# Four drains of GpSimd at other places in a graph network layer

## The chip, the cores and the metric

The kernel runs on one core of a Trainium2 chip. The metric is the device time of one execution in microseconds (us). The core's engines are TensorE (PE in the profile; its weight loads PEld), VectorE (DVE), ScalarE (ACT), GpSimd (POOL) and SyncE (SP); "POOLq" is the instruction sequencer of POOL. Before the change the median of three runs is 772.03 us (771.48 to 772.25).

## What is computed

One layer of a graph network with a residual: 100,000 nodes with 128 features, 25,000 edges with 64 features. `dst` is sorted.

```python
h = jnp.maximum(_layernorm(x, axis=-1), 0.0)
# _L0_gnn_ref(h, edge_index, edge_attr, ...):
m_in = jnp.concatenate([x[row], edge_attr], axis=1)          # x is h here
h = jax.nn.relu(m_in @ msg_w1 + msg_b1)
messages = h @ msg_w2 + msg_b2
aggregated = jax.ops.segment_sum(messages, col, num_segments=x.shape[0])
u_in = jnp.concatenate([x, aggregated], axis=1)
u = jax.nn.relu(u_in @ upd_w1 + upd_b1)
updated_x = u @ upd_w2 + upd_b2
# and at the end
x = x + updated_x
```

## The kernel before

The work is cut into 49 groups (`G`, the last is `LAST` = 48). A group is 2048 nodes, read as one tile of 128 partitions x 16 rows, and 512 edges, as 128 x 4 rows. Every node is computed as if it had no edges, and its row is stored by SyncE. Beside that, the edges of the group are computed: the rows of the source nodes and of the destination nodes are gathered from `x`, the messages are summed along runs of equal destination, and for the last edge of each run the whole updated row of the destination node is computed. That row is then scattered over the one that SyncE stored.

Gathers and scatters are indirect DMAs, which GpSimd issues, four to a helper call. `first_gather` (line 409, 16 DMAs) fetches groups 0 and 1, `gather` (line 505) all others, into a ring of eight buffers (`RE`): `xs` for the source rows, `xd` for the destination rows. `scatter` (line 510) writes the rows of `xd` to the output.

GpSimd's order is written out by hand. After a few fills it waits for `s_first` and runs the first gathers, then the gathers of groups 2 and 3, and then the loop over the turns g = 0 to 48. Turn g gathers group g + 4 (`EDGE_AHEAD`; so turns 45 to 48 gather nothing) and scatters group g - 1. Before a gather into a used buffer it waits for its last reader and its last scatter (`s_ye`, `s_scat`, `s_keep`), before a scatter for the edge sum of that group on DVE (`v_oute`, line 911) and for SyncE's store of the nodes (`s_store`, line 534). At the end of turns 47 and 48 stands `pool.drain()` (line 537). Behind the loop GpSimd waits until all scatters so far have landed (line 539), skips a branch for edges that could not be scattered before (line 541), waits for the last edge sum and the last store, scatters group 48 and waits until that has landed.

A drain is an instruction of GpSimd's sequencer; what stands behind it on GpSimd is issued when it is over.

DVE needs the gathered rows of group g + 1 during group g, for their statistics (line 724). PE, ACT and DVE work through the groups in the same order, each at its own pace by semaphores. SyncE loads and stores the node tiles.

Of the kernel before, what the change touches and what calls it, by code (L numbers as in the profile page):

```python
# [6 lines left out]
def bass_preln_gnn(  # L7
# [46 lines left out]
    LAST = G - 1  # L54
# [27 lines left out]
    with ctx:  # L82
# [308 lines left out]
        def _(pool):  # L391
# [15 lines left out]
            def first_gather(n, t, g, landed_sem):  # L407
                for c in range(C):
                    pool.indirect_dma_start(t[:, c, :], None, x,  # L409
                                            bass.IndirectOffsetOnAxis(first_idx[:, n, g, c:c + 1], 0)).then_inc(landed_sem, 16)  # L410

            pool.wait_ge(s_first, 1)
            first_gather(0, xs[0], 0, s_xs0)
            first_gather(1, xd[0], 0, s_src[0])
# [88 lines left out]
            def gather(n, t, g):  # L503
                for c in range(C):
                    pool.indirect_dma_start(t[:, c, :], None, x,  # L505
                                            bass.IndirectOffsetOnAxis(in_idx[:, g, n, c:c + 1], 0)).then_inc(s_src[g % RE], 16)

            def scatter(g, table):
                for c in range(C):
                    pool.indirect_dma_start(out, bass.IndirectOffsetOnAxis(table[:, g, c:c + 1], 0), xd[g % RE][:, c, :], None,  # L510
                                            bounds_check=NODES - 1, oob_is_err=False).then_inc(s_scat[g % RE], 16)
# [6 lines left out]
            for g in range(G):  # L518
                n, old = g + EDGE_AHEAD, g + EDGE_AHEAD - RE
                if n < G:  # L520
                    if old >= 0:
                        pool.wait_ge(s_ye, 2 * old + 1)
                    gather(0, xs[n % RE], n)
                    if old >= 0:
                        pool.wait_ge(s_scat[n % RE], 16 * C * (old // RE + 1))
                        pool.wait_ge(s_keep[n % RE], 16 * (old // RE + 1))
                    gather(1, xd[n % RE], n)
                if g == 1:
                    pool.wait_ge(s_idx, 2)
                    pool.wait_ge(s_late_flag, 1)  # L530
                    late = pool.value_load(flags[0:1, 1:2])
                if g > 0:
                    pool.wait_ge(v_oute, g)
                    pool.wait_ge(s_store[(g - 1) % R], 16 * ((g - 1) // R + 1))
                    scatter(g - 1, row_idx)
                if g >= LAST - 1:
                    pool.drain()
            for k in range(RE):
                pool.wait_ge(s_scat[k], 16 * C * (LAST // RE))
# [546 lines left out]
```

## Time and profile before

| | |
|---|---|
| median of the runs | 772.03 us (771.48 to 772.25) |
| the profiled execution: its time | 771.94 us |
| its span, first to last instruction | 769.9 us |
| PE busy | 740.0 us, 96% |
| DVE busy | 702.4 us, 91% |
| ACT busy | 693.3 us, 90% |
| POOL busy | 573.3 us, 74% |
| chain that ended last | PE 61%, POOL 25%, issue 10% |

All rows come from one profiled execution. Times are us from the start of the span. A gap that the profile puts down to "issue" is one for which it shows no wait; instructions of a sequencer, such as a drain, are not counted as busy, and what happens in one can stand as such a gap. A share of busy time is a mean over the run, and does not tell whether the time in between could have been used.

### The profile page before, as it was taken

Reading aid. Unit: us, or ns where it says so; the run is one execution under the profiler, and the core shown is the slowest. Engines: PE = TensorE matmul, PEld = TensorE weight load, DVE = VectorE, ACT = ScalarE, POOL = GpSimd, SP = SyncE. Lnnn points to the kernel's source line nnn. Section 1 sums busy time; section 2 is a strip of 40 time slices with the busy share of each in tenths; the row PEclk is TensorE's granted clock in tenths of the full one; section 3 lists DMA queues with packets and bytes.
Section 4 is the critical chain, followed back from the end, with each engine's and each line's share of the span. In section 5 each row is a group of like instructions: output and inputs, shape, how many; then the busy total and the mean of one; then the engine's idle time right before and its main releaser. Section 6 shows DMA issues by size and latency. Waiting matters only on the chain.

```text
span 769.9 us, 15252 instructions
## 1 busy us (share of the span) xinstructions
PE 740.0 (96%) x4242; PEld 541.7 (70%) x4242; DVE 702.4 (91%) x2579; ACT 693.3 (90%) x1537; POOL 573.3 (74%) x599
## 2 busy tenths in 40 slices
PE   2899999999999999999999999999999999999992
PEld 2677777777777777767776777777677777777772
DVE  6799999999999999999999999999999999999961
ACT  4799999999999999999999999999999999999991
POOL 6777777777777777777777777777777777777754
PEclk9999999999999999999999999999999999999996
DMA  6567666765766776677577666757666765776531
GB/s 194 190 206 233 231 188 238 229 215 207 236 234 196 246 241 208 215 231 238 197 252 243 201 229 215 252 193 249 243 202 235 243 221 204 241 243 199 186 136 66
DMA packets 75263, 166.01 MB, mean 216 GB/s; under 512 B 39405, under 2 KB 46853, under 8 KB 62765
## 3 DMA queue, kind: packets, MB, share of 16 engines
q1 hardware_dynamic: 54924, 128.53, 47.7%
q0 software_dynamic: 18816, 36.12, 16.4%
q10 hardware_dynamic: 1440, 0.40, 0.3%
q8 instruction: 35, 0.57, 0.3%
q14 instruction: 48, 0.39, 0.2%
HBM read 90.59 MB, written 76.86 MB: 217 GB/s over the span
## 4 chain that ended last, share of the span: by engine, by line
PE 61%; POOL 25%; issue 10%; DVE 2%; DMA 1%; POOLq 1%; ACT 0%; SPq 0%; DVEq 0%
PE bP L954 15%; PE bO L967 15%; PE bT L945 11%; POOL out_dram L510 9%; POOL xs L505 7%; POOL xd L505 7%; PE bP L1009 4%; PE bE L967 4%; PE bP L1012 4%; PE bM L1028 3%; PE bM L1026 3%; POOL xs L409 1%; POOL xd L409 1%; PE bM L945 1%; PE bE L961 1%
## 5 line engine op out<-in xcount | busy, mean ns | idle before, releaser
L510 POOL DMA_INDIRECT out_dram<-xd,row_idx x192 | 192.0, 1000 | 67.9 <-issue 67.3
L967 PEld LDWEIGHTS bO<-U,uT 128*128 128x128 f32 x1568 | 198.3, 192 | 47.3 <-issue 46.8
L505 POOL DMA_INDIRECT xs<-in_x_dram,in_idx x188 | 181.5, 966 | 57.3 <-issue 56.4
L505 POOL DMA_INDIRECT xd<-in_x_dram,in_idx x188 | 178.1, 948 | 57.3 <-issue 57.3
L967 PE MATMUL bO<-U,uT 128*128 128x128 f32 x1568 | 207.2, 275 | 0.0
L954 PE MATMUL bP<-hT,U1a 128*128 128x512 f32 x392 | 205.1, 605 | 1.2 <-ACT uT L642 1.2
L860 DVE TENSOR_TENSOR xin<-bO,xin 128x512 f32<-128x512 f32 x196 | 134.0, 684 | 30.3 <-PE bO L967 29.2
L724 DVE BATCH_NORM_STATS2 st<-xin 128x6 f32<-128x128 f32 x784 | 155.8, 274 | 2.5 <-DMA xin<-in_x_dram 2.3
L570 ACT ACTIVATE y<-xin,shift,rstd 128x128 f32<-128x128 f32 x344 | 148.1, 495 | 0.0
L642 ACT ACTIVATE uT<-bP,c 128x512 f32<-128x512 f32 x196 | 133.6, 681 | 13.3 <-PE bP L954 13.3
L793 DVE TENSOR_SCALAR y<-xin,mean,rstd 128x128 f32<-128x128 f32 x440 | 127.9, 361 | 5.8 <-DVE rstd L773 0.9
L945 PE MATMUL bT<-ident,y 128*128 128x128 f32 x784 | 121.9, 279 | 1.8 <-DVE y L793 1.8
L565 ACT ACTIVATE hT<-bT 128x512 f32<-128x512 f32 x196 | 115.4, 589 | 6.3 <-PE bT L945 0.8
L945 PEld LDWEIGHTS bT<-ident,y 128*128 128x128 f32 x784 | 90.2, 142 | 38.7 <-ACT y L570 35.6
L584 ACT ACTIVATE ys<-xs,shift,rstd 128x128 f32<-128x128 f32 x196 | 80.8, 483 | 17.7 <-DVE shift L784 17.7
L584 ACT ACTIVATE yd<-xd,shift,rstd 128x128 f32<-128x128 f32 x196 | 85.5, 491 | 0.0
L954 PEld LDWEIGHTS bP<-hT,U1a 128*128 128x128 f32 x392 | 63.1, 191 | 29.3 <-issue 23.4
L790 DVE COPY bO<-c 128x512 f32<-128x512 f32 x98 | 67.6, 690 | 1.7
L885 DVE TENSOR_TENSOR_SCAN run<-mask,run,bM 128x512 f32<-128x512 bf16 x49 | 62.7, 1280 | 0.5 <-PE bM L1028 0.5
L967 PEld LDWEIGHTS bE<-U,ueT 128*128 128x128 f32 x392 | 51.5, 192 | 1.8
L967 PE MATMUL bE<-U,ueT 128*128 128x128 f32 x392 | 51.7, 275 | 0.0
L1009 PE MATMUL bP<-eaT,W1b 128*128 128x256 f32 x196 | 50.5, 380 | 0.0
(109 smaller groups left out, 912.3 us busy)
## 6 DMA issues: line engine op xcount, KB each, us to landing
xin<-in_x_dram SPq DMA_DIRECT2D x49, 1024.0 KB
out_dram<-xin SPq DMA_DIRECT2D x48, 1024.0 KB, 4.1
erow_dram<-xd SPq DMA_DIRECT2D x48, 256.0 KB, 4.6
ea<-in_edge_attr_dram SPq DMA_DIRECT2D x49, 128.0 KB
mask<-mask_dram SPq DMA_DIRECT2D x49, 128.0 KB, 3.4
out_dram<-xd,row_idx POOLq DMA_INDIRECT x192
xs<-in_x_dram,in_idx POOLq DMA_INDIRECT x188
xd<-in_x_dram,in_idx POOLq DMA_INDIRECT x188
```

Of the source, the lines that this page charges most:

```text
L505: pool.indirect_dma_start(t[:, c, :], None, x, bass.IndirectOffsetOnAxis(in_idx[:, g, n, c:c + 1], 0)).then_inc(s_src[g % RE], 16)
L510: pool.indirect_dma_start(out, bass.IndirectOffsetOnAxis(table[:, g, c:c + 1], 0), xd[g % RE][:, c, :], None, bounds_check=NODES - 1, oob_ ...
L565: return nc.scalar.activation(o, i, ACT.Relu, scale=SQD)
L570: last = nc.scalar.activation(y[s][:, j, :], xin[r][:, j, :], ACT.Identity, scale=rstd[s][:, j:j + 1], bias=shift[s][:, j:j + 1])
L584: last = nc.scalar.activation(tile[s][:, k, :], t[:, k, :], ACT.Identity, scale=rstd[s][:, T + j:T + j + 1], bias=shift[s][:, T + j:T + j ...
L642: nc.scalar.activation(uT[k][:, :, :].rearrange("d c p -> d (c p)"), bP[0][:, :], ACT.Relu, bias=c1[:, 0:1]).then_inc(a_u, 1)
L724: last = nc.vector.bn_stats(st[:, j, :], t[:, k, :])
L793: return V_.tensor_scalar(y[s][:, k, :], xin[r][:, k, :], mean[s][:, k:k + 1], rstd[s][:, k:k + 1], ALU.subtract, ALU.mult)
L860: V_.tensor_tensor(out=o, in0=bO[q % 2][:, :], in1=o, op=ALU.add).then_inc(v_out, 1)
L945: last = nc.tensor.transpose(bank[:, k * P:(k + 1) * P], t, ident[:, :])
L954: mm(bP[0][:, :], U1a[:, :], h[:, :], start=True, stop=True).then_inc(p_pre, 1)
L967: last = mm(bank[:, c * D:(c + 1) * D], u[:, c, :], U2[:, :], start=False, stop=c == 3, skip_group_check=seeded)
```

## The change

A drain is added at GpSimd's begin, ahead of the wait for `s_first`. In the loop, the drains at the ends of turns 47 and 48 become drains at the ends of turns 1, 24 and 47. So the one at turn 47, ahead of the scatter of group 47, stays; the one at turn 48, ahead of the scatter of group 48, goes. The order of all other instructions is the same on all engines. From here on lines behind the first drain count one more.

```diff
@@ -409,6 +409,7 @@
                     pool.indirect_dma_start(t[:, c, :], None, x,
                                             bass.IndirectOffsetOnAxis(first_idx[:, n, g, c:c + 1], 0)).then_inc(landed_sem, 16)
 
+            pool.drain()
             pool.wait_ge(s_first, 1)
             first_gather(0, xs[0], 0, s_xs0)
             first_gather(1, xd[0], 0, s_src[0])
@@ -533,7 +534,7 @@
                     pool.wait_ge(v_oute, g)
                     pool.wait_ge(s_store[(g - 1) % R], 16 * ((g - 1) // R + 1))
                     scatter(g - 1, row_idx)
-                if g >= LAST - 1:
+                if g in (1, LAST // 2, LAST - 1):
                     pool.drain()
             for k in range(RE):
                 pool.wait_ge(s_scat[k], 16 * C * (LAST // RE))
```

## Rows read from the trace of the kernel before

**Rows 1.** The page: span, then busy time of each engine, share, count.
```profile
span 769.9 us, 15252 instructions
PE 740.0 (96%) x4242; PEld 541.7 (70%) x4242; DVE 702.4 (91%) x2579; ACT 693.3 (90%) x1537; POOL 573.3 (74%) x599
```

**Rows 2.** The page, groups by line: count, busy us, mean ns, idle before, releaser.
```profile
L510 POOL DMA_INDIRECT out_dram<-xd,row_idx x192 | 192.0, 1000 | 67.9 <-issue 67.3
...
L505 POOL DMA_INDIRECT xs<-in_x_dram,in_idx x188 | 181.5, 966 | 57.3 <-issue 56.4
L505 POOL DMA_INDIRECT xd<-in_x_dram,in_idx x188 | 178.1, 948 | 57.3 <-issue 57.3
```

**Rows 3.** Timeline of POOL, begin and turns 1 and 24: start, us, idle before.
```profile
1.70 0.29 POOL L403 TENSOR_SCALAR_AFFINE_SELECT ident<-ident 128x128 f32<-128x128 f32 x1 [0.16 <-POOL ones L401]
4.69 1.13 POOL L409 DMA_INDIRECT xs<-in_x_dram,first_idx  x1 [2.70 <-DVE first_idx L716]
...
70.13 0.98 POOL L510 DMA_INDIRECT out_dram<-xd,row_idx  x1 [0.30 <-issue]
71.42 0.99 POOL L505 DMA_INDIRECT xs<-in_x_dram,in_idx  x1 [0.30 <-issue]
...
422.16 0.98 POOL L510 DMA_INDIRECT out_dram<-xd,row_idx  x1 [0.30 <-issue]
423.45 0.99 POOL L505 DMA_INDIRECT xs<-in_x_dram,in_idx  x1 [0.30 <-issue]
```

**Rows 4.** Timeline of POOL, the end: last gather, then scatters 46, 47, 48.
```profile
723.86 0.94 POOL L505 DMA_INDIRECT xd<-in_x_dram,in_idx  x1 [0.31 <-issue]
...
744.49 0.98 POOL L510 DMA_INDIRECT out_dram<-xd,row_idx  x1 [0.30 <-issue]
755.25 0.98 POOL L510 DMA_INDIRECT out_dram<-xd,row_idx  x1 [9.78 <-issue]
...
759.10 0.98 POOL L510 DMA_INDIRECT out_dram<-xd,row_idx  x1 [0.30 <-issue]
762.96 0.98 POOL L510 DMA_INDIRECT out_dram<-xd,out_idx  x1 [2.88 <-issue]
...
766.82 0.98 POOL L510 DMA_INDIRECT out_dram<-xd,out_idx  x1 [0.30 <-issue]
```

**Rows 5.** Timeline of DVE: source rows of group 48, the last two edge sums.
```profile
730.69 0.85 DVE L724 BATCH_NORM_STATS2 st<-xs 128x6 f32<-128x128 f32 x4
...
741.16 0.68 DVE L911 TENSOR_TENSOR xd<-bE,xd 128x512 f32<-128x512 f32 x1
...
755.89 0.69 DVE L911 TENSOR_TENSOR xd<-bE,xd 128x512 f32<-128x512 f32 x1 [0.41 <-PE bE L967]
```

**Rows 6.** Source views, lines 1075 and 82: ns min/median/max, first and last start us.
```profile
L1075 POOLq DRAIN  x1: 188/188/188, 0.4 to 0.4; - x1
...
L82 SPq COMPARE_BRANCH  x1: 38/38/38, 757.8 to 757.8; - x1
...
L82 POOLq COMPARE_BRANCH  x1: 38/38/38, 769.1 to 769.1; - x1
L82 POOLq DRAIN  x1: 375/375/375, 769.2 to 769.2; - x1
```

**Rows 7.** Source view of line 537, the kernel's own drains.
```profile
L537 POOLq DRAIN  x2: 4922/12677/20432, 733.9 to 756.6; - x2
```

**Rows 8.** The chain that ended last, 735 to 770 us: start, us, what.
```profile
745.47 8.95 issue
754.42 0.02 POOLq L534
...
760.09 1.52 issue
761.60 0.02 POOLq L539
```

**Rows 9.** DMA queues, 749.5 to 754.4; 747 to 748; whole run: packets, MB, share.
```profile
q1 hardware_dynamic: 218, 0.38, 20.0%
...
q8 instruction: 1, 0.02, 5.5%
...
q8 instruction: 35, 0.57, 0.3%
```

## The prediction

> **What bounds the kernel now.** I read the page first: span 769.9 us, PE busy 740.0 us (96%) and POOL 573.3 us (74%) [rows 1]. The POOL share misleads. Its groups by line show 192 scatters at 1000 ns and 376 gathers at 948 to 966 ns, each with some 0.3 us of idle "issue" in front (57.3 us over 188 gathers) [rows 2]. One indirect DMA after the other therefore takes about 1.25 to 1.32 us from start to start, and twelve of them fill a turn with about 15.3 us. In the timeline of POOL this row never breaks between 4.69 us and the end of the last scatter of group 46 at 745.47 us [rows 3, 4]. POOL's own sequencer runs ahead and the DMAs stand in a queue, so whatever stops POOL in between comes out of its end undiminished.
>
> The compute of the last group is over at 756.58 us (the edge sum on DVE, 755.89 + 0.69), and SyncE has seen its last store land by 757.8 us [rows 5, 6]. The span ends 12 us later. What fills that time is POOL alone: scatter of group 47 from 755.25 to 760.08, then scatter of group 48 from 762.96 to 767.80, its landing at 769.1, and the exit [rows 4, 6]. So the end is set by the time at which scatter 47 starts, as long as scatter 48 still starts after about 758 us.
>
> Scatter 47 starts at 755.25 although its edge rows were summed by 741.16 + 0.68 = 741.84 us [rows 5]. In front of it stands the largest idle of POOL, 9.78 us [rows 4]. The source view of line 537 names it: two drains, 20.4 us from 733.9 and 4.9 us from 756.6 [rows 7]. The first runs beside the queue that is still full until 745.47; what it costs is the tail behind that, 8.95 us, and then 0.83 us until the next DMA runs. The second has a tail of 1.52 us behind 760.09 [rows 8]. The first tail is no waiting for data: from 749.5 to 754.4 us the DMA engines carry packets of SyncE's queue q1 alone, and none of GpSimd's q0 [rows 9]. Those two tails are the only prices of such a drain in this trace. By the code the first has 580 indirect DMAs behind it (16 first gathers, 47 groups x 8 = 376 gathers, 47 groups x 4 = 188 scatters), the second 4.
>
> **The change part by part.** *Drain at the begin.* POOL's last fill ends at 1.70 + 0.29 = 1.99 us and its first gather waits until 4.69 us for the indices [rows 3]. A drain of the framework right at the start, behind four memsets, took 188 ns, and the one at the exit, with everything landed, 375 ns [rows 6]. I take 0.4 us, hidden in 2.7 us of waiting: cost nothing, and if that cover were gone, 0.4 us.
>
> *Drain behind turn 1.* It stands between the scatter of group 0 (last DMA 70.13 + 0.98) and the gather for group 6 (71.42) [rows 3]. There have been 16 + 16 + 8 + 8 + 4 = 52 indirect DMAs. The trace has no drain in mid-stream, so I bound its tail: below by 1.52 us, above by 8.95 us. For the value I put a line through the two known tails: (8.95 - 1.52) / (580 - 4) = 0.0129 us for each DMA since the drain before. That makes 1.52 + 48 x 0.0129 = 2.14 us. Added to it is the restart, 0.83 us in place of the usual 0.30, so 0.53 us.
>
> *Drain behind turn 24.* Between 422.16 + 0.98 and 423.45 us [rows 3]. Since the drain of turn 1: 23 turns x 12 = 276 DMAs, 1.52 + 272 x 0.0129 = 5.03 us, and again 0.53 us. Queued behind each of the two are all later gathers and scatters; who waits for them is DVE's statistics. At both places a gather is over three to four groups ahead of its use. At the end it is not: the last gather of group 48 ends at 724.80 and, with the 1.3 us that the last scatter took to land (767.80 to 769.1), is there at about 726.1; DVE takes that group's source rows at 730.69 [rows 4 to 6]. That is 4.6 us of room against a delay of 2.14 + 5.03 + 2 x 0.53 = 8.23 us. So compute of the last group comes about 3.6 us later, the last store is in at about 761.4 instead of 757.8. That still lies before scatter 48, so it costs nothing; the cover is about 5 us.
>
> *Drain at turn 47.* It stays where it is, with 20 x 12 + 3 x 4 = 252 DMAs since turn 24 in place of 580: 1.52 + 248 x 0.0129 = 4.72 us, a saving of 4.23 us.
>
> *Drain at turn 48, gone.* Behind it POOL waits for the landing of scatter 47 anyway. A scatter lands 1.3 us behind its end [rows 4, 6]; the drain's tail was 1.52 us. Worth 0.2 us; at most the 1.52, at least nothing.
>
> **Sum.** Scatter 47 starts later by 2.14 + 5.03 + 4.72 + 2 x 0.53 - 8.95 = +4.0 us, and scatter 48 by 4.0 - 0.2 = +3.8 us, and with it the end. The profiled execution took 771.94 us, 0.09 below the median of 772.03: about 775.8 us by the median. The result hardly rests on the line being straight. If the 7.4 us above 1.52 are paid once by whichever drain first comes behind indirect DMAs, or belong to turn 47 whatever ran before, the sum is the same: two more tails of 1.52 and two restarts of 0.53 are added, and 0.2 goes.
>
> **The rivals.** *Faster: the long tail is not proportional.* If it only builds up somewhere between 276 and 580 DMAs, all three drains cost 1.52 us: 3 x 1.52 + 1.06 - 8.95 - 0.2 = -3.5 us, 768.5 us. Compute and the last store (757.8) are then still in time for scatter 48 at 759.4. It decides from three tails whose sum is under 8.1 us; under 6.5 us it is faster by over 0.2%. A tail that grows with the square would give about 1.6 + 3.2 + 2.9 = 7.7 us, and no difference: 771.6 us. Two points cannot tell a line from a bend; for the bend speaks nothing but that.
>
> *Much slower: the tail is full early.* If 276 DMAs already cost 8.95 us, the sum is 2.14 + 8.95 + 1.06 - 0.2 = +12 us, 783.9 us.
>
> *One payment at the begin.* If the first of these drains pays the 7.4 us wherever it stands, the one at the begin lasts from 1.99 to about 9.4 us. The first gather moves from 4.69 to about 10.3, and the whole kernel hangs on it: +5.6 us for compute, which ends with its last store at 763.4. At POOL's end it is 5.6 + 2 x (1.52 + 0.53) + 1.52 - 8.95 - 0.2 = +2.1 us: 774.1 us. Against it: a drain ran on POOL at 0.4 us and took 188 ns [rows 6]. The Trainium skill (GPSIMD Engine Reference, Instruction dispatch) says that the first call of freshly loaded GpSimd code pays about 6 us without an instruction of its own in the profile. By that rule the dear first and cheap second drain would be such a load, and with its 6 us in place of the 7.4 this rival would come out at about 772.7 us, an estimate. The trace shows one instruction packet of 0.02 MB at 747 to 748 us, of 35 over the whole run [rows 9], and no load that fills 9 us.
>
> **How the numbers follow.** Chances: conserved sum, 775.8 us: 0.46, of its own 774.5 to 777.5; bent, faster: 0.26 (768.5); bent, no difference: 0.13 (771.6); one payment at the begin: 0.08 (774.1); full early: 0.07 (783.9). About 0.2%, 1.5 us, is what a measurement of this kernel can tell from no change. Faster 0.26, within it 0.13, slower 0.61. Range 768.6 to 779.0: it holds most of the faster case, and leaves out its lower edge and the dear cases above.
>
> **What would show it.** In the profile after, line 537 (now 538) should have drains behind turns 1, 24 and 47, with POOL idle about 3, 6 and 5.6 us; scatter 47 should start at about 759.3 and scatter 48 at about 766.8; DVE should wait 3 to 4 us for the rows of group 48. Idle of about 2 us at all three and no wait of DVE is the faster rival. A first gather later than 5 us speaks for the payment at the begin. Wrong would be above all that tails follow the count, since only two are known.

## The result and the profile after

The changed kernel takes 784.82 us (784.71 to 784.99, four runs) against 772.02 us before: the ratio is 1.0161, with a 95% interval of 1.0149 to 1.0173. That is 12.8 us slower, where 3.8 us slower was forecast. The profiled span went from 769.9 us to 782.6 us.

The new drains come first. These are rows of the source views of lines 412, 538 and 82 of the changed kernel (ns min/median/max, first and last start in us).

```profile
L412 POOLq DRAIN  x1: 41/41/41, 2.0 to 2.0; - x1
...
L538 POOLq DRAIN  x3: 19517/23217/24234, 54.8 to 744.0; - x3
...
L82 SPq COMPARE_BRANCH  x1: 38/38/38, 767.9 to 767.9; - x1
...
L82 POOLq COMPARE_BRANCH  x1: 38/38/38, 781.5 to 781.5; - x1
L82 POOLq DRAIN  x1: 702/702/702, 781.6 to 781.6; - x1
```

The drain at the begin is over in 41 ns. The other three stand beside a full queue for some 15 us each, so their length says little. What they cost is POOL's idle behind the queue, in the timeline of POOL (start, us, what; idle before):

```profile
4.01 1.13 POOL L409 DMA_INDIRECT xs<-in_x_dram,first_idx  x1 [2.02 <-DVE first_idx L717]
...
69.04 0.98 POOL L511 DMA_INDIRECT out_dram<-xd,row_idx  x1 [0.30 <-issue]
75.12 0.99 POOL L506 DMA_INDIRECT xs<-in_x_dram,in_idx  x1 [5.10 <-issue]
...
426.37 0.98 POOL L511 DMA_INDIRECT out_dram<-xd,row_idx  x1 [0.30 <-issue]
437.01 0.99 POOL L506 DMA_INDIRECT xs<-in_x_dram,in_idx  x1 [9.65 <-issue]
...
757.39 0.98 POOL L511 DMA_INDIRECT out_dram<-xd,row_idx  x1 [0.30 <-issue]
768.12 0.98 POOL L511 DMA_INDIRECT out_dram<-xd,row_idx  x1 [9.74 <-issue]
...
775.37 0.98 POOL L511 DMA_INDIRECT out_dram<-xd,out_idx  x1 [2.41 <-issue]
...
779.23 0.98 POOL L511 DMA_INDIRECT out_dram<-xd,out_idx  x1 [0.30 <-issue]
```

Before [rows 3, 4], the gaps behind turns 1 and 24 were 0.30 us, the one ahead of scatter 47 was 9.78 and the one ahead of scatter 48 2.88. So the change pays gaps of 5.10 and 9.65 us in mid-stream and gets almost nothing back at turn 47 (9.74). Scatter 47 starts at 768.12 instead of 755.25, 12.9 us later, and the end follows it. The first gather starts 0.68 us earlier (4.01 against 4.69).

Compute falls back too, but does not set the end. In the waits of DVE (us in total, times, longest) there is a line that the kernel before did not have. The last edge sum of DVE, shown below it, is 10.0 us later than in [rows 5]:

```profile
DVE st L725 <- DMA xd<-in_x_dram,in_idx: 17.3, 11, 2.6
```

```profile
765.92 0.69 DVE L912 TENSOR_TENSOR xd<-bE,xd 128x512 f32<-128x512 f32 x1 [0.41 <-PE bE L968]
```

It ends at 766.61, and SyncE has its last store in at 767.9. Scatter 48 starts at 775.37: it waits for POOL, not for them.

### The profile page after: what moved, and what is told of

It is laid out like the page before. It is cut to its first block, busy times and chain, and to the rows that moved or that the text cites. A ratio compares the mean times of both kernels' runs of the same rounds, so it can differ in the third digit from the quotient of the medians.

```text
span 782.6 us, 15253 instructions
## 1 busy us (share of the span) xinstructions
PE 744.0 (95%) x4242; PEld 541.7 (69%) x4242; DVE 701.5 (90%) x2579; ACT 694.1 (89%) x1537; POOL 572.8 (73%) x599
## 4 chain that ended last, share of the span: by engine, by line
PE 51%; POOL 30%; issue 12%; DVE 3%; DMA 2%; POOLq 1%; ACT 0%; SPq 0%; DVEq 0%
PE bP L955 12%; PE bO L968 12%; POOL out_dram L511 11%; PE bT L946 10%; POOL xs L506 9%; POOL xd L506 9%; PE bP L1010 3%; PE bP L1013 3%; PE bE L968 3%; PE bM L1029 3%; PE bM L1027 3%; POOL xs L409 1%; POOL xd L409 1%; PE bM L946 1%; DMA xd<-in_x_dram,first_idx 1%
## 5 line engine op out<-in xcount | busy, mean ns | idle before, releaser
L725 DVE BATCH_NORM_STATS2 st<-xs 128x6 f32<-128x128 f32 x196 | 42.0, 275 | 20.3 <-DMA xd<-in_x_dram,in_idx 17.3
```

Of the source, the lines that this page charges most:

```text
L725: last = nc.vector.bn_stats(st[:, j, :], t[:, k, :])
```

## The experiments

After the result the theory was: a drain's tail grows with the number of indirect DMAs since the drain before, about 0.083 us each, and is full at about 8.9 us ("theory C" below). The slope comes from the exit drain, which took 375 ns behind 4 DMAs [rows 6] and 702 ns behind 8. The rivals are named in each expectation. The tail is the part of a drain that lies behind the end of the last DMA before it. Each of the first three experiments ran once; the argument rests on gaps and records in their traces, not on their total times.

**A curve in one run.**

```diff
-                if g >= LAST - 1:
+                if g in (1, 2, 4, 7, 12, 18, 25, 33, 42, 47, 48):
                     pool.drain()
```

> The kernel before with drains at the ends of turns 1, 2, 4, 7, 12, 18, 25, 33, 42, 47 and 48: 52, 12, 24, 36, 60, 72, 84, 96, 108, 36 and 4 indirect DMAs since the drain before. Theory C (a drain's tail grows with the count of indirect DMAs since the last drain, about 0.083 us each as the exit drains with 4 and 8 say, and is full at about 8.9 us): tails 4.3, 1.5 (landing), 2.0, 3.0, 5.0, 6.0, 7.0, 8.0, 8.9, 3.0 and 1.5 us; the run ends near 816 us. Rival L (the line of the prediction, 0.0129 us each): 2.1, 1.6, 1.8, 1.9, 2.2, 2.4, 2.5, 2.7, 2.8, 1.9, 1.5 us, near 788 us. Rival P (the place: a drain in mid-loop costs 8.9 us whatever ran before, the one at turn 1 half of it): 8.9 us at all from turn 2 to turn 47, near 850 us.

It took 822.67 us, against 816 expected. The timeline of POOL in this run, the first DMA behind each drain up to turn 47 (idle before it in brackets; 0.77 us of that, 0.87 at turn 47, is the restart):

```profile
76.44 0.99 POOL L505 DMA_INDIRECT xs<-in_x_dram,in_idx  x1 [5.10 <-issue]
...
96.68 0.99 POOL L505 DMA_INDIRECT xs<-in_x_dram,in_idx  x1 [5.28 <-issue]
...
130.25 0.99 POOL L505 DMA_INDIRECT xs<-in_x_dram,in_idx  x1 [3.20 <-issue]
...
179.55 0.99 POOL L505 DMA_INDIRECT xs<-in_x_dram,in_idx  x1 [3.76 <-ACT yd L584]
...
263.41 0.99 POOL L505 DMA_INDIRECT xs<-in_x_dram,in_idx  x1 [7.66 <-issue]
...
362.76 0.99 POOL L505 DMA_INDIRECT xs<-in_x_dram,in_idx  x1 [7.98 <-issue]
...
478.15 0.99 POOL L505 DMA_INDIRECT xs<-in_x_dram,in_idx  x1 [8.68 <-issue]
...
609.37 0.99 POOL L505 DMA_INDIRECT xs<-in_x_dram,in_idx  x1 [8.95 <-issue]
...
756.43 0.99 POOL L505 DMA_INDIRECT xs<-in_x_dram,in_idx  x1 [9.64 <-issue]
...
806.38 0.98 POOL L510 DMA_INDIRECT out_dram<-xd,row_idx  x1 [4.09 <-issue]
```

| DMAs since the drain before | 52 | 12 | 24 | 36 | 60 | 72 | 84 | 96 | 108 | 36 |
|---|---|---|---|---|---|---|---|---|---|---|
| tail: idle less restart, us | 4.3 | 4.5 | 2.4 | 3.0 | 6.9 | 7.2 | 7.9 | 8.2 | 8.9 | 3.2 |
| theory C as expected (0.083 each; at 12 the landing) | 4.3 | 1.5 | 2.0 | 3.0 | 5.0 | 6.0 | 7.0 | 8.0 | 8.9 | 3.0 |

The line of the prediction (1.6 to 2.8 us in this table) and the theory of the place (8.9 us from turn 2 on) are both out: the end of a turn in mid-loop costs 3.0 us behind 36 DMAs and 8.9 behind 108, and that of turn 47, which cost 8.9 us behind 252 and 580, costs 3.2 behind 36. (The line with 3.76 us names a wait for ACT as its end. It is not the cause: the drain's record of that turn, 18.25 us from 160.5, ends 3.0 us behind the last DMA as well.) Theory C holds within 0.4 us at 24, 36, 52, 96 and 108, but four values stand above it, by 3.0 us at 12, 1.9 at 60, 1.2 at 72 and 0.9 at 84. Together they make 7.0 us, about what the run took beyond the 816. At 12 the data themselves came late. In the DMA queues of the stretch 93.5 to 95.5 us (packets, MB, share), which begins 2.1 us behind the end of the last scatter at 91.4, GpSimd's queue q0 still moves packets beside a load of SyncE:

```profile
q1 hardware_dynamic: 70, 0.44, 52.7%
q0 software_dynamic: 32, 0.02, 3.6%
```

Its last packets are over 3.5 us behind that end, and the drain one microsecond later. The drains at 60, 72 and 84 have q0 packets up to 3.8 to 4.1 us behind the end as well (those at 96 and 108 up to 3.9 and 3.3, where the tail is nearly full anyway), those at 24 and 36 only up to 1.4 us. So at 12 the drain ended only behind late landings, by about what 12 DMAs cost. That late landings are also what lifts 60, 72 and 84 fits, but is not shown; how the two overlap is open.

**Time, or data on their way?**

```diff
+                if g == 1:
+                    pool.wait_ge(v_oute, 5)
+                if g == LAST // 2:
+                    pool.wait_ge(s_scat[(g - 1) % RE], 16 * C * ((g - 1) // RE + 1))
                 if g in (1, LAST // 2, LAST - 1):
                     pool.drain()
```

> The changed kernel, but the drain of turn 1 stands behind a wait for the edge sum of group 4 (about 100 us, everything landed long before), and the drain of turn 24 behind the landing of scatter 23. Theory C: the count alone matters, so the drain of turn 1 still lasts 52 x 0.083 = 4.3 us though POOL has long been idle, and that of turn 24 still 8.9 us behind its last landing or end. Rival T (the tail grows with the time since the last drain): about 6.3 us at turn 1. Rival W (the tail is waiting for data on their way): under 0.5 us at both.

It took 816.05 us. Here the first two drains of line 542 stand alone, with nothing in the queue, so their record is their cost (ns min/median/max):

```profile
L542 POOLq DRAIN  x3: 4310/8867/23354, 99.7 to 775.1; - x3
```

The drain of turn 1 starts at 99.7 us, 30 us behind the last DMA, and still takes 4.31 us, against 4.32 in the changed kernel at 70 us. The one of turn 24, behind landed data, takes 8.87 us. It is neither the time that has passed nor the waiting for data. (4.31 - 0.04) / 52 = 0.082 us for each DMA. Of these 52, 48 are gathers; ahead of the exit drains, at 0.083 us each, stand scatters alone. So the kind of DMA makes no difference that shows.

**DMAs, or rows?**

```diff
+                if g == 1:
+                    for p in (0, 32):
+                        for n, t in enumerate((xs[6], xs[7], xd[6], xd[7])):
+                            for c in range(C):
+                                pool.indirect_dma_start(t[p:p + 16, c, :], None, x,
+                                                        bass.IndirectOffsetOnAxis(in_idx[0:16, 6 + n % 2, n // 2, c:c + 1], 0)).then_inc(s_extra, 16)
                 if g in (1, LAST // 2, LAST - 1):
                     pool.drain()
+                if g == 1:
+                    pool.wait_ge(s_extra, 16 * 16 * 2)
```

The line that declares the new semaphore `s_extra` is not shown.

> The changed kernel with 32 more indirect gathers ahead of the drain of turn 1, of 16 rows each instead of 128, into buffers that are not yet in use (a wait for them stands behind the drain). Theory C by DMA: 84 x 0.083 = 7.0 us at turn 1. Theory C by rows or descriptors: 52 + 32/8 = 56 DMAs' worth of rows, 4.7 us, or up to 4.9 us with a closing descriptor for each DMA. Without any influence 4.3 us. The drains of turns 24 and 47 stay at 8.9 us. The run is longer than the changed kernel by what the 32 gathers take.

It took 824.91 us. POOL's timeline at turn 1:

```profile
106.32 0.84 POOL L541 DMA_INDIRECT xd<-in_x_dram,in_idx  x1 [0.31 <-issue]
114.84 0.98 POOL L506 DMA_INDIRECT xs<-in_x_dram,in_idx  x1 [7.68 <-issue]
```

7.68 less the restart is 6.9 us, which is 84 x 0.082 + 0.04: the thirty-two DMAs with an eighth of the rows count as thirty-two DMAs. One thing keeps this short of proof. The last four of them landed late: q0 still moves 64 packets 2.0 to 2.4 us behind the end of the last DMA. By rows the price would be 56 x 0.082 + 0.04 = 4.6 us, and with those 2.4 us added in full, as at 12 DMAs in the curve, 7.0 us as well. At 60, 72 and 84 DMAs landings of about 4 us went with no more than 0.9 to 1.9 us, which speaks for the count of DMAs. The full tail at turn 24 was 9.4 us in this run, so "full" is not one number.

**One drain undone.** The changed kernel without the drain of turn 24:

```diff
-                if g in (1, LAST // 2, LAST - 1):
+                if g in (1, LAST - 1):
```

> The changed kernel without the drain of turn 24 (528 indirect DMAs between turns 1 and 47). Theory C with a full tail: turn 47 stays at 8.9 us, and the whole 8.88 + 0.77 - 0.30 = 9.4 us come back: 784.8 - 9.4 = 775.4 us. Rival L: turn 47 goes up by what turn 24 saved, and the time stays within 1 us of 784.8. The rest against the kernel before, 3.4 us, is then the drain of turn 1.

774.66 us, against 772.15 for the kernel before in the same set of runs: ratio 1.0032 (1.0020 to 1.0045). Taking the drain of turn 24 away gives back 10.2 us, and the tail at turn 47 does not grow although 528 DMAs stand before it instead of 252: 9.10 us of idle against 9.74.

```profile
758.74 0.98 POOL L511 DMA_INDIRECT out_dram<-xd,row_idx  x1 [9.10 <-DVE xd L912]
```

(DVE is named as the releaser, but the edge sum that scatter 47 waits for ended at 743.2 us; what ended at 757.9 is that of group 48. The drain's record, 22.54 us from 735.3, ends at 757.8.) So the tail is full before 252, and the curve puts that at about 100. What is left against the kernel before, 2.5 us, is the drain of turn 1 (5.10 - 0.30 = 4.8 us) less 0.7 us at the begin, 0.7 at turn 47 (9.10 against 9.78 before) and smaller terms that were not taken apart.

**Each set of drains by itself.** The kernel before, with the drain at the begin added:

```diff
+            pool.drain()
             pool.wait_ge(s_first, 1)
             first_gather(0, xs[0], 0, s_xs0)
```

> The kernel before with the drain at the begin alone. Theory C: nothing is outstanding there, so the drain takes 0.04 us, hidden. In the changed kernel the first gather stood 0.28 us behind the end of DVE's index copy, in the kernel before 0.92 us: if that belongs to this drain, the first gather moves from 4.69 to about 4.0 us and the end with it: 771.5 us, 0.6 us under the kernel before. Rival: it is by chance, and the time is 772.1 us. The rival of a payment at the begin would give 774 us.

771.34 us, against 772.37 for the kernel before beside this and the next three: ratio 0.9988 (0.9979 to 0.9997). The chain that ended last shows where it comes from. In the kernel before, 0.94 us passed between the end of DVE's index copy and the first gather:

```profile
3.56 0.19 DVE first_idx L716
...
3.79 0.90 issue
4.69 1.13 POOL xs L409
```

With the drain it is 0.28 us:

```profile
3.51 0.19 DVE first_idx L717
...
3.69 0.28 issue
3.97 1.13 POOL xs L409
```

The same, without the drain of turn 48:

```diff
-                if g >= LAST - 1:
+                if g == LAST - 1:
                     pool.drain()
```

> The drain at the begin and the one at turn 47, none at turn 48: the best set of drains that theory C allows. Without the drain of turn 48, scatter 48 starts about 0.4 us earlier (gap of 2.41 us in the changed kernel, 2.88 before), and the exit drain takes 0.70 instead of 0.38 us: about 0.1 us less than with the begin alone, 771.4 us.

771.22 us, ratio 0.9983 (0.9974 to 0.9992), the lowest of all, but not to be told from the kernel with the begin alone.

No drain of the kernel's own:

```diff
-                if g >= LAST - 1:
-                    pool.drain()
```

> No drain of the kernel's own. Theory C: the exit drain finds the queue full and takes 8.2 to 9.4 us behind the last landing. Scatter 47 starts at about 748.5 and scatter 48 at about 758.5 us, lands at 764.6, and the end comes at about 774 us: 776.2 us of device time. Rival Q (the payment belongs to a drain in the loop, and an exit drain costs 0.4 us as it did so far): 767.7 us.

776.85 us, ratio 1.0058 (1.0042 to 1.0074). The payment moves to the exit. These are the source view of line 82, and the timeline of POOL at scatters 47 and 48, which both wait for the stores of SyncE and for no drain:

```profile
L82 POOLq DRAIN  x1: 8889/8889/8889, 765.3 to 765.3; - x1
```

```profile
748.34 0.98 POOL L510 DMA_INDIRECT out_dram<-xd,row_idx  x1 [2.27 <-DMA out_dram<-xin]
...
759.01 0.98 POOL L510 DMA_INDIRECT out_dram<-xd,out_idx  x1 [5.83 <-DMA out_dram<-xin]
```

Only at turn 48:

```diff
-                if g >= LAST - 1:
+                if g == LAST:
                     pool.drain()
```

> The drain at turn 48 alone, behind scatter 47. Theory C: scatter 47 starts at about 748.5 us, ends at 753.3, the drain's tail of 8.2 to 8.9 us ends at about 762, scatter 48 starts at about 763.2 us against 762.96 before: 772.3 us, no difference. Rival Q: a tail of 1.5 us, 768 us.

771.69 us, ratio 0.9996 (0.9986 to 1.0005): no difference. The full tail stands behind scatter 47 instead of in front of it:

```profile
762.84 0.98 POOL L510 DMA_INDIRECT out_dram<-xd,out_idx  x1 [10.64 <-issue]
```

## Why the prediction was wrong

**What held.** POOL is a row without breaks; stops in it come out at its end; scatter 47 sets the end; compute has room. All of that is in the profile after. The sign was right for this reason. The cover was larger than said, 7.5 us instead of about 5: the last store was in at 767.9, and scatter 48 started at 775.37.

**The step that failed** is the price of a tail: "For the value I put a line through the two known tails". The two points lie on both sides of a bend. The true line is six times steeper (0.083 against 0.0129 us for each DMA) and ends at about 8.9 us, after some 107 DMAs: (8.87 - 0.04) / 0.0825. Term by term:

| term | put at | measured |
|---|---|---|
| tail at turn 1 (52 DMAs) | 2.14 | 4.32 |
| tail at turn 24 (276) | 5.03 | 8.88 |
| tail at turn 47 (252) | 4.72 | 8.87 |
| two restarts, less the usual 0.30 each | 1.06 | 0.95 |
| drain of turn 48 gone | -0.2 | -0.47, and +0.33 at the exit |
| begin | 0 | -0.68 |

The three tails make 22.07 us instead of 11.89. That is 10.2 us more. The begin and the other small terms, and POOL's own pace (scatter 46 ended 12.9 us later, where the gaps and the begin make 13.5), take 1.2 back, and the 9.0 between forecast and result are that.

**The sentence that should have warned me** is the one that the sum "hardly rests on the line being straight". It looked at one payment that is shared out or lies in one place, and held the total fixed. That is wrong where a payment fills up again: each drain beyond some 107 DMAs pays it in full. The rival "the tail is full early" had this, with 783.9 us and a chance of 0.07; it came within 1 us and was given too little. In part that was luck: its tail at turn 1 was still the line's 2.14 us, 2.2 too short, and terms that it did not have, the begin and POOL's pace above all, made up for over half of that.

**It could be read beforehand.** The exit drain took 375 ns behind 4 DMAs with everything landed [rows 6]. I used that row as the price of a drain that finds nothing to do. Against the 188 ns at the start it is about 0.047 us for each DMA; 580 of them would make some 27 us, three times the tail that was there. So a limit had to lie in between, and a tail of 8.95 us behind 580 DMAs was more likely a full one than a point on a line. The tail of 1.5 us at 4 DMAs, my other point, was in the main the landing of those four (1.3 us) and no price of the count.

**The other rivals.** A bend the other way (three tails of 1.52 us, or a square) is out by the curve. A payment at the begin is out: 41 ns. With it goes the load of code that the Trainium skill (GPSIMD Engine Reference, Instruction dispatch) puts at about 6 us for a first call of freshly loaded code: the dear drain is dear again and again, and the first was cheap.

**Compute.** It was to be 3.6 us late and was 10.0: POOL is 13.6 us behind from turn 24 on (437.01 against 423.45), not 8.2, and DVE waits for gathered rows. The prediction had them in time at turn 24, as gathered three to four groups ahead of their use. In time they were not so far ahead. Behind turn 24 POOL gathers group 29; in the kernel before, its last gather ended at 433.30 us and DVE took its rows at 446.99, 13.7 us later and less than one turn of 15.3 us. So the first of the eleven waits comes at group 29 and not at group 48. Here are DVE's rows of that group before and after:

```profile
446.99 0.85 DVE L724 BATCH_NORM_STATS2 st<-xs 128x6 f32<-128x128 f32 x4
```

```profile
449.42 0.87 DVE L725 BATCH_NORM_STATS2 st<-xs 128x6 f32<-128x128 f32 x4 [2.57 <-DMA xd<-in_x_dram,in_idx]
```

This cost nothing at the end.

## What to carry to other kernels

In these runs a drain of GpSimd is paid by the indirect DMAs issued since the last one, about 0.08 us each up to some 100, so that more drains are more payments and a full one costs about 8.9 us wherever it stands. The exit has such a drain in any case (8.89 us where the kernel had none of its own); one drain of the kernel's own belongs at a late place where GpSimd waits for something else, and none in a stretch where its DMAs stand back to back. When a price is read from two points, look for a third, cheap row (here the exit drain) before drawing a line.

## What the runs showed that I had not expected

- Behind a drain at the begin the first indirect DMA starts 0.28 us after the copy it waits for, not 0.94, and the whole kernel is slightly faster (ratio 0.9988). All six runs with that drain show about 0.3 us there and all four without it about 0.95. The profile shows no record of what POOL does in those 0.9 us, so the cause is open.
- A full tail lay between 8.2 and 9.4 us: 8.23 behind 528 DMAs, 8.87 to 8.90 in most drains, 9.2 where turn 48 had the only drain, and 9.40 in one with late landings. What makes the difference is open. That it is full would fit a queue of limited length. The Trainium skill (DMA: Bandwidth & Descriptors, SWDGE vs HWDGE vs iDMA) has GpSimd append its descriptors to rings in a part of SBUF set aside for them; that the limit is such a ring was not tried here, and DMAs of 16 rows seem to count like those of 128.
